# First attention layer: transposing two row groups in one VectorE instruction, and softmax denominators from four 32-column matmuls

**Trace summary.** One profiled execution on the slowest core, in us unless ns is written; L12 is line 12 of the kernel. 1 busy time (PEld: TensorE's weight loads), 2 busy tenths in 40 slices (PEclk: granted clock), 3 DMA queues, 4 the chain that ended last, 5 costly groups with the idle time before them and its releaser, 6 DMA issues. The chain is left out here.

```text
span 5031.1 us, 142643 instructions
## 1 busy us (share of the span) xinstructions
PE 4798.8 (95%) x46338; PEld 2761.8 (55%) x46338; DVE 4659.2 (93%) x6610; ACT 3717.4 (74%) x5769; POOL 1242.4 (25%) x5139
## 2 busy tenths in 40 slices
PE   3899999999999999999976999999999999999999
PEld 1444444444444444444433666666666666666666
DVE  4899999999999999999867999999999999999997
ACT  2555556666666666666534999999999999999998
POOL 0555555555555555555400000000000000000000
PEclk7999999999999999999988999999999999999999
DMA  9777765333533335333134212231214111141110
GB/s 249 174 170 164 165 137 101 70 75 71 108 71 72 74 71 108 70 76 67 43 125 153 76 56 75 84 123 56 75 56 150 57 74 57 73 134 74 58 71 27
DMA packets 328008, 476.95 MB, mean 95 GB/s; under 512 B 95968, under 2 KB 211168, under 8 KB 309520
## 3 DMA queue, kind: packets, MB, share of 16 engines
q1 hardware_dynamic: 311056, 467.89, 35.1%
q10 hardware_dynamic: 16896, 8.39, 0.6%
HBM read 408.62 MB, written 67.57 MB: 95 GB/s over the span
## 5 line engine op out<-in xcount | busy, mean ns | idle before, releaser
L1413 ACT ACTIVATE b_z<-b_z,b_nm 128x1024 f32<-128x1024 f32 x1024 | 1167.7, 1142 | 687.4 <-POOLq L1211 687.3
L1358 DVE CUSTOM_DVE_ANT_0 b_z<-b_s_ps,b_mask 128x1024 f32<-128x1024 f32 x1024 | 1206.4, 1214 | 108.9 <-PE b_s_ps L1234 99.4
L947 ACT ACTIVATE d_z<-d_z,d_nm 128x1024 f32<-128x1024 f32 x1024 | 1186.6, 1159 | 26.8 <-DVE d_nm L875 26.8
L1234 PE MATMUL b_s_ps<-b_k,b_q 64*32 64x512 f32 x16384 | 1044.7, 606 | 78.6 <-DVE b_mx L1358 64.5
L968 ACT ACTIVATE d_pt<-d_t_ps 128x1024 f32<-128x1024 f32 x1024 | 1051.5, 1027 | 42.1 <-PE d_t_ps L688 42.1
L688 PE MATMUL d_t_ps<-ident,d_z 128*128 128x128 f32 x8192 | 1016.2, 277 | 0.4 <-ACT d_pt L968 0.4
L724 PE MATMUL d_o_ps<-d_pt,d_v 128*64 128x256 f32 x8192 | 997.4, 385 | 0.0
L688 PEld LDWEIGHTS d_t_ps<-ident,d_z 128*128 128x128 f32 x8192 | 886.5, 141 | 166.7 <-ACT d_z L947 77.9
L1368 DVE STREAM_TRANSPOSE b_z<-b_z 128x768 f32<-128x768 f32 x1024 | 939.0, 956 | 1.7 <-ACT b_z L1413 1.7
L821 DVE SCALAR_TENSOR_TENSOR d_z<-d_f_low,f,d_f_bc 128x2048 f32<-128x2048 f32 (+1 forms) x256 | 737.0, 2879 | 3.7 <-DMA d_f_low<-f 3.7
L842 DVE CUSTOM_DVE_ANT_0 d_z<-d_z,d_mask 128x2048 f32<-128x2048 f32 (+1 forms) x256 | 721.7, 2819 | 0.2 <-DVE d_z L821 0.2
(11 more groups left out here) (89 smaller groups left out, 3258.8 us busy)
## 6 DMA issues: line engine op xcount, KB each, us to landing
d_mask<-masks SPq DMA_DIRECT2D x128, 1024.0 KB, 6.7
b_mask<-masks SPq DMA_DIRECT2D x384, 256.0 KB, 6.8
b_adj<-in_adj SPq DMA_DIRECT2D x128, 512.0 KB, 9.4
masks<-b_mask SPq DMA_DIRECT2D x128, 256.0 KB, 4.0
b_q<-queries SPq DMA_DIRECT2D x256, 64.0 KB, 2.6
d_f_bc<-f SPq DMA_DIRECT2D x8, 2048.0 KB, 7.1
d_f_low<-f SPq DMA_DIRECT2D x8, 1536.0 KB, 10.9
b_z<-in_x SPq DMA_DIRECT2D x4, 2048.0 KB, 16.5
```

The lines of the kernel that those rows point to most:

```text
L947: nc.scalar.activation(zc, zc, ACT.Exp, bias=nm[:, v8:v8 + 1], accum_out=rs[:, v8, e:e + 1]).then_inc(s["exp"], 1)
L1234: mm = pe.matmul(s_ps[32 * i:32 * i + 32, bank + j, :], q_sb[DH * j:DH * j + DH, h2, 32 * g:32 * g + 32], k_sb[DH * j:DH * j + DH, h2, i, ...
L1358: nc.vector.tensor_tensor_reduce(out=z[:, sl, g, :], in0=s_ps[:, bank:bank + 2, :].rearrange("p b n -> p (b n)"), in1=mask[:, slot, g, :], ...
L1413: nc.scalar.activation(z[:, sl, g, :], z[:, sl, g, :], ACT.Exp, bias=nm[:, sl, g:g + 1], accum_out=rs[:, sl, g:g + 1]).then_inc(s["exp"], 1)
```

**Old kernel.**

| what | value |
|---|---|
| time, median of 3 runs | 5031.56 us (5030.45 to 5031.97) |
| profiled execution, its own time | 5032.83 us |
| its span in the trace | 5031.1 us |
| PE (TensorE) busy | 4798.8 us, 95% |
| DVE (VectorE) busy | 4659.2 us, 93% |
| ACT (ScalarE) busy | 3717.4 us, 74% |
| L1358 masking and maximum, 128x1024 | 1024 times, 1214 ns |
| L1368 transpose (`flip`), 128x768 | 1024 times, 956 ns |
| L1376, L1378, L1381 denominators on VectorE | 127, 161 and 166 ns each, once a unit |
| L1261 `total` on TensorE | 2 weight loads and 2 matmuls a unit, 192 and 216 ns each |

**Task.**

```python
h = jnp.maximum(_layernorm(x, axis=-1), 0.0)
# layer 0
q = h.reshape(n, 8, -1).transpose(1, 0, 2) * SCALE       # SCALE = 64 ** -0.5
k = x2.reshape(n, 8, -1).transpose(1, 0, 2)
vv = v.reshape(n, 8, -1).transpose(1, 0, 2)
scores = jnp.einsum('hnd,hmd->hnm', q, k)
scores = jnp.where(adj > 0, scores, NEG_FILL)            # -9e15
attn = jax.nn.softmax(scores, axis=-1)
x = x + jnp.einsum('hnm,hmd->hnd', attn, vv).transpose(1, 0, 2).reshape(n, -1)
# layer 1: the same shape of work, with scores leaky_relu(f2[:, None] + f1[None, :])
# and values h @ W per head; then x + out again
```

**Change tried.**

`flip` transposes two neighbouring row groups in one instruction of 2 x 768 elements per partition, and waits for the exponential of the second. `total` becomes four matmuls: each takes the sums of two row groups (every fourth column of `rs`) and adds the four quarters of each of the 32 rows straight into the 32 partitions where the output has that row. `add_up` then takes the reciprocal from PSUM at once; the multiplication with `pick` and the reduction are gone, and `stack4` shrinks to 128x32.

```diff
--- before.py
+++ after.py
@@ -996,7 +996,7 @@
     STEPS, FLIP_STEPS = BLK, NB // 2
     W = UNITS
     UP = 2 * GROUPS
-    stack2, stack4, pick = stacks
+    stack2, stack4 = stacks
     with ExitStack() as ctx:
         sb = lambda n, shape, dt: ctx.enter_context(nc.sbuf_tensor("b_" + n, shape, dt))
         z = sb("z", [P, 2, G8, QTR], F32)
@@ -1012,9 +1012,7 @@
         top = sb("top", [32, 4, 2], F32)
         nm = sb("nm", [P, 2, G8], F32)
         rs = sb("rs", [P, 2, G8], F32)
-        den = sb("den", [P, G8], F32)
-        rsum = sb("rsum", [P, SUB], F32)
-        rinv = sb("rinv", [P, SUB], F32)
+        rinv = sb("rinv", [P, 2, SUB], F32)
         s_ps = ctx.enter_context(nc.psum_tensor("b_s_ps", [P, 4, 512], F32))
         t_ps = ctx.enter_context(nc.psum_tensor("b_t_ps", [P, G8 * P], F32))
         o_ps = ctx.enter_context(nc.psum_tensor("b_o_ps", [P, 2, 512], F32))
@@ -1258,8 +1256,11 @@
                 pe.wait_ge(s["exp"], u.at(G8, G8 * du + G8))
                 if u.exists(du - 2):
                     pe.wait_ge(s["added"], u.at(1, du - 1))
-                pe.matmul(o_ps[:, sl, 384:384 + G8], stack4[:], rs[:, sl, :], start=True, stop=True,
-                          skip_group_check=True).then_inc(s["den"], 1)
+                for i in range(4):
+                    mm = pe.matmul(o_ps[32 * i:32 * i + 32, sl, 384:384 + SUB], stack4[:],
+                                   rs[:, sl].rearrange("p (s k) -> p s k", k=4)[:, :, i], start=True, stop=True,
+                                   tile_position=(0, 32 * i), skip_group_check=True)
+                mm.then_inc(s["den"], 1)
 
             def weigh(u, du, n):
 
@@ -1361,11 +1362,13 @@
                     accum_out=mx[:, sl, g:g + 1]).then_inc(s["masked"], 1)
 
             def flip(u, du, g):
+
                 if not u.exists(du):
                     return
                 sl = (u.j + du) % 2
-                dve.wait_ge(s["exp"], u.at(G8, G8 * du + g + 1))
-                nc.vector.transpose(z[:, sl, g, 0:FLIP], z[:, sl, g, 0:FLIP]).then_inc(s["flipped"], 1)
+                dve.wait_ge(s["exp"], u.at(G8, G8 * du + g + 2))
+                both = z[:, sl, g:g + 2, 0:FLIP]
+                nc.vector.transpose(both, both).then_inc(s["flipped"], 2)
 
             def add_up(u, du):
                 if not u.exists(du):
@@ -1373,18 +1376,13 @@
                 sl, parity = u.j % 2, ((u.j + du) % 4) // 2
                 dve.wait_ge(s["den"], u.at(1, du + 1))
                 dve.wait_ge(s["o_turned"], u.at(1, du + 1))
-                nc.vector.tensor_tensor(den[:], o_ps[:, sl, 384:384 + G8], pick[:], ALU.mult).then_inc(s["sums"], 1)
-                dve.wait_ge(s["sums"], u.at(3, 3 * du + 1))
-                nc.vector.tensor_reduce(rsum[:], den[:].rearrange("p (s g) -> p s g", s=SUB), AX.X, ALU.add)\
-                    .then_inc(s["sums"], 1)
-                dve.wait_ge(s["sums"], u.at(3, 3 * du + 2))
-                nc.vector.reciprocal(rinv[:], rsum[:]).then_inc(s["sums"], 1)
-                dve.wait_ge(s["sums"], u.at(3, 3 * du + 3))
+                nc.vector.reciprocal(rinv[:, sl], o_ps[:, sl, 384:384 + SUB]).then_inc(s["sums"], 1)
+                dve.wait_ge(s["sums"], u.at(1, du + 1))
                 dve.wait_ge(res_in[parity], u.loop * 4 + 16 * ((u.j + du) // 4 + 1))
                 for sub in range(SUB):
                     r = res[:, parity, sub, DH * sl:DH * sl + DH]
                     ins = nc.vector.scalar_tensor_tensor(
-                        out=r, in0=o_ps[:, sl, 256 + DH * sub:256 + DH * sub + DH], scalar=rinv[:, sub:sub + 1],
+                        out=r, in0=o_ps[:, sl, 256 + DH * sub:256 + DH * sub + DH], scalar=rinv[:, sl, sub:sub + 1],
                         in1=r, op0=ALU.mult, op1=ALU.add)
                 ins.then_inc(s["added"], 1)
 
@@ -1392,8 +1390,7 @@
                 for r in range(4):
                     masked(u, 2 * r)
                     masked(u, 2 * r + 1)
-                    for g in (2 * r, 2 * r + 1):
-                        flip(u, *((-1, g + 4) if r < 2 else (0, g - 4)))
+                    flip(u, *((-1, 2 * r + 4) if r < 2 else (0, 2 * r - 4)))
                     if r == 0:
                         make_mask(u)
                     if r == 3:
@@ -1455,8 +1452,7 @@
 
         ident = ctx.enter_context(nc.sbuf_tensor("ident", [P, P], F32))
         stack2 = ctx.enter_context(nc.sbuf_tensor("stack2", [P, DH], F32))
-        stack4 = ctx.enter_context(nc.sbuf_tensor("stack4", [P, 4, 32], F32))
-        pick = ctx.enter_context(nc.sbuf_tensor("pick", [P, 2, 4], F32))
+        stack4 = ctx.enter_context(nc.sbuf_tensor("stack4", [P, 32], F32))
         f2 = ctx.enter_context(nc.sbuf_tensor("f2", [P, V_ALL], F32))
         q_dram = nc.dram_tensor("queries", [PAIRS, NT, P, P], F32, kind="Internal").ap()
         mask_dram = nc.dram_tensor("masks", [NT, P, N], BF16, kind="Internal").ap()
@@ -1474,24 +1470,20 @@
             @block.gpsimd
             def _(pool):
                 n = 0
-                for tile in (ident, stack2, stack4, pick):
+                for tile in (ident, stack2, stack4):
                     nc.gpsimd.memset(tile[:], 0.0).then_inc(made, 1)
                     n += 1
                 pool.wait_ge(made, n)
                 for tile, shift, pattern, count in ((ident, P, [[-1, P]], 1), (stack2, DH, [[-1, DH]], 2),
-                                                    (stack4, 32, [[0, 4], [-1, 32]], 4)):
+                                                    (stack4, 32, [[-1, 32]], 4)):
                     for i in range(count):
                         ones_where(tile[:], -shift * i, pattern).then_inc(made, 1)
                         n += 1
                         pool.wait_ge(made, n)
-                for i in range(4):
-                    nc.gpsimd.memset(pick[32 * i:32 * i + 32, :, i:i + 1], 1.0).then_inc(made, 1)
-                    n += 1
-                    pool.wait_ge(made, n)
 
         idp = (ident, made)
         attend0(nc, x, x1_dram, v, adj, x2t, q_dram, mask_dram, idp,
-                (stack2, stack4[:].rearrange("p k r -> p (k r)"), pick[:].rearrange("p s g -> p (s g)")), sem)
+                (stack2, stack4), sem)
         prepare1(nc, x1_dram, w, a, v1_dram, f1_dram, part_dram, f2, idp, sem)
         attend(nc, 1, x1_dram, out, v1_dram, mask_dram, idp, stack2, sem, f_dram=f1_dram,
                part_dram=part_dram, f2=f2)
```

**Estimate beforehand.** It took TensorE as the limit after the first pair of heads, and a loop through TensorE and VectorE during it. Terms +17 - 3 - 8 gave about 6 us longer, 5038 us, 8 in 10 between 5018 and 5060.

**Outcome.** New time over old: 0.9981, so close to no change.

The changed kernel takes 5021.9 us, median of 16 runs (5018.01 to 5026.64), against 5031.41 us for the kernel before in the same number of runs (5027.21 to 5034.07). The ratio is 0.9981, with a 95% interval from 0.9974 to 0.9989: 9.5 us faster, where 6 us slower had been forecast.

A forecast was written before the change was run, and what follows sets the result against it.

The forecast's parts named there:

- VectorE gains of 11 us: First attention layer: 3 us from transposes in the first pair plus some 8 us at VectorE's loop edge.
- four narrow matmuls at 0.15 to 0.2 us more a unit, 14 to 19 us: TensorE, sums right ahead of scores: 0.15 to 0.2 us more per unit, unhidden in 96 units, 14 to 19 us.
- The loop edge, taken at 8 us: VectorE's loop edge, every fourth unit: 0.48 us of idling may shrink by 0.35 us, some 8 us over the layer.
- The rest of VectorE's savings absorbed by waiting: VectorE, first layer: little removed time lies on the path; a shorter denominator only makes VectorE wait for scores.
- The transpose counted once a unit in the first pair, 3 us: First pair, transpose between masking and conversion: 0.08 us saved in each of 32 units, 3 us.
- the matmuls' cost vanishes there: First pair: the added TensorE time for the narrow matmuls disappears in TensorE's 1.81 us wait for VectorE.
- The way named to the other side: Narrow matmuls side by side in the old slot, shorter VectorE chain starts scores earlier: 5015 us; faster by over 0.2%: 0.22.

**Why the prediction was wrong.**

The prediction had the places of the gains right and the sizes wrong, and so the sign: it weighed a TensorE cost of 14 to 19 us against VectorE gains of 11 us, and forecast 6 us slower. The measured change is 9.5 us faster. That the measured 5021.9 us lies inside the stated 5018 to 5060 is owed to the width of that range and not to its sum.

**The main cause.** The gain comes from VectorE's loop edge. Every fourth unit of work (256 rows of one head), the branch and the registers for the next waits run only once the denominator's chained operations (multiplication, reduction, reciprocal) have let VectorE's sequencer through; before the change the first masking behind the edge therefore began 1.71 us after its score matmuls, and not 1.36, and the unit that ends with it took 18.27 us. TensorE, which has no slack in the three later pairs of heads, 96 units (398.94 of 400 us busy), needs the score bank that this masking frees, and its next score matmuls began 0.20 us late. So the delay was not made up: the next unit took 18.00 us, and those away from the edge 17.91 to 17.92. With two of the three denominator operations gone, the branch is over in time, and the masking waits for its scores again. With the denominator shortened alone the kernel took 5020.35 us against 5031.73, and four units 71.67 us instead of 72.09; with everything of the change kept but the denominator made long again it took 5034.47 us, and four units 72.17.

**The step that failed: four narrow matmuls at 0.15 to 0.2 us more a unit, 14 to 19 us.** They cost 0.05 us. The trace shows four units at 71.87 us with the whole change and 71.67 us with the old matmul and the short denominator, a difference of 0.20, so 96 units cost 4.8 us. The prediction let the sums' 0.21 us on TensorE grow to about 0.4, as the weight loads and the matmuls went from two of each to eight. They shrank to 0.17 us; what was added, 0.09 us, stands in the transposes ahead of them. The groups by line from 200 to 2500 us, the kernel before first (busy us, mean ns of one, idle before):

```profile
L1261 PE MATMUL b_o_ps<-b_rs,stack 128*128 128x8 f32 x248 | 35.7, 216 | 0.0
...
L1260 PE MATMUL b_o_ps<-b_rs,stack 128*32 128x2 f32 x992 | 30.2, 182 | 0.0
L1260 PEld LDWEIGHTS b_o_ps<-b_rs,stack 128*32 128x32 f32 x992 | 19.6, 108 | 20.8 <-issue 20.8
```

992 matmuls of 182 ns are 181 us end to end and occupy 30.2, so about six overlap; of the wide ones it was 1.5. (The ends are modelled, so these are rough.) The Trainium skill says, in "TensorE: Matmul & The Clock Gate", section "Part 3: Packing small matmuls — row/col tiling", that the array can be addressed in 32x32 tiles and that several matmuls with tile positions of their own then run in it at the same time; these rows agree, and no run put the narrow matmuls on one position.

**The loop edge, taken at 8 us: the mechanism was right, the size too small.** The prediction counted 0.35 us once an edge; the unit that begins there is slower too (18.00 against 17.92). In the run with the short denominator alone four units are 0.43 us shorter, over 24 edges of the later pairs 10.2 us. The first pair's edges add about 0.37 us each (20.46 against 20.09 us for the units that end there), some 2 us.

**The rest of VectorE's savings absorbed by waiting: right.** VectorE's busy time fell by 73.6 us, 0.57 a unit (4659.2 to 4585.6 over 128 units), and in the later pairs units away from the edges gained nothing: 17.92 us before, 17.92 with the short denominator alone or with merged transposes alone.

**The transpose counted once a unit in the first pair, 3 us: right in kind, half in size.** A merged pair saves 0.06 us, not 0.08, and regular units went from 20.09 to 20.03 us: over the 24 units of the first pair's loop 1.4 us. That the matmuls' cost vanishes there was right: with merged transposes alone these units took 20.03 us, and with the whole change 20.03 too.

**The way named to the other side, narrow matmuls side by side in the old slot and TensorE let go earlier, 5015 us: nearest to what happened.** The slot did hold them, but the transposes ahead of them gave back more than it saved, and TensorE is let go earlier only at the edges.

The corrected sum is 4.8 us for the matmuls, less 10.2 for the later edges, 2 for those of the first pair and 1.4 for the transposes: 8.8 us faster, against 9.5 measured (the interval reaches from 5.5 to 13 us). Its terms were read from the traces after the result was known.

**What to carry to other kernels.**

An unrolled loop can have a price once a turn, in the engine whose queue branches, and it shows only if the lengths of the units of work are listed one by one: here a mean of 18.02 us hides one of 18.27 that ends at the loop edge, one of 18.00 behind it and two of 17.91 to 17.92. Where an engine has just enough slack for its ordinary units, look at what stands last before its branch; shortening that can pay although the engine is off the path everywhere else. Unrolling further is no safe way to fewer edges: here VectorE's loop over eight units instead of four halved the number of edges and made each so much dearer that the kernel took 5062.01 us against 5031.73, 30 us more.

**What was unexpected of the hardware.**

- A taken branch on VectorE's queue took 0.29 us from the branch to the loop's next register operation in a loop of 216 instructions, and 2.8 us in one of 429, with 87 packets on the instruction queue instead of 30. The Trainium skill says, in "Runtime: NRT & Kernel Launch", section "Instruction fetch mechanics", that a taken branch whose target is outside a small window of instructions must fetch it first; the two loops agree with that, and where the limit lies wasn't tried.
- The four narrow matmuls were cheaper than the wide one (0.17 us against 0.21, from the start of the sums to the start of the scores behind them), but the 128-column transposes just ahead of them took 1.02 us to the next start instead of 0.93. That holds in both kernels with the narrow matmuls and in none without. Why the step between the two forms costs that was left open.
- During the first pair single units take 21.4 us instead of 20.03, each with the granted clock at 1.2 GHz instead of 2.4 for part of it; from 250 us on the profiled execution after the change had 8 of them, the one before 5, which hid 4.1 us of the gain in its trace.
